# A scan in eight turns: loops written out as straight code, and four input splits moved into the first steps

## The diff under test

All eight turns become straight code on all five engines (SyncE included), so G is a plain number everywhere. The high and low splits of units 4 to 7 of the first sequence leave the stretch before the first turn and are done in steps 0, 2, 4 and 6 of turn 0; TensorE's wait for all 8 units before the first turn goes, and `proj_x` waits for the units that it reads (a wait that it has when `ahead(G)` holds). The condition on `x_bank` keeps the banks of turn 0 as they were. A new wait, semaphore or instruction of work isn't added.

```diff
-    ahead = lambda G: isinstance(G, int) and G == 0
-    new_seq = lambda G, n: isinstance(G, int) and NC * 2 * TURN_B <= NC * 2 * G + n < NC * 2 * TURN_B + NC
+    ahead = lambda G: G == 0
+    new_seq = lambda G, n: NC * 2 * TURN_B <= NC * 2 * G + n < NC * 2 * TURN_B + NC
...
     def turns(eng, step):
 
-        with eng.Fori(0, TURN_B - 1) as G:
-            for n in range(STEPS):
-                step(G, n, 0)
-        for G in (TURN_B - 1, TURN_B):
+        for G in range(TURNS):
             for n in range(STEPS):
                 step(G, n, G // TURN_B)
-        with eng.Fori(TURN_B + 1, TURNS - 1) as G:
-            for n in range(STEPS):
-                step(G, n, 1)
-        for n in range(STEPS):
-            step(TURNS - 1, n, 1)
...
-        return flat((psYo, psYd)[j]) if ahead(G) and q % 2 else psX[:, j, :]
+        return flat((psYo, psYd)[j]) if ahead(G) and q < 4 and q % 2 else psX[:, j, :]
...
@@ SyncE @@
-            with sp.Fori(0, TURN_B - 1) as G:
-                turn(G, 0)
-            turn(TURN_B - 1, 0)
-            turn(TURN_B, 1)
-            with sp.Fori(TURN_B + 1, TURNS - 1) as G:
-                turn(G, 1)
-            turn(TURNS - 1, 1)
+            for G in range(TURNS):
+                turn(G, G // TURN_B)
...
@@ ScalarE, in step, n even @@
                     y_high(G, n)
...
+                    if G == 0 and n < 2 * (UNITS - 4):
+                        unit_high(0, 4 + n // 2)
                     decay(G, n + 3, 0)
...
@@ ScalarE, before the first turn @@
-            for m in range(4, UNITS):
-                unit_high(0, m)
             turns(act, step)
...
@@ VectorE, in step @@
+                if G == 0 and n < 2 * (UNITS - 4) and even:
+                    unit_low(4 + n // 2)
                 add_out(G, n)
...
@@ VectorE, before the first turn @@
-            for m in range(4, UNITS):
-                unit_low(m)
             turns(dve, step)
...
@@ TensorE, before the first turn @@
             pe.wait_ge(rest_in, 48)
-            pe.wait_ge(xl_ok, UNITS)
             pe.wait_ge(g0_out, GT)
             pe.wait_ge(cleared, 6)
             turns(pe, step)
```

More of the change, by code:

```diff
@@ L1244, in turn @@
                     a = m + 2
-                    past = isinstance(G, int) and a >= SEGS and (G + 1) % TURN_B == 0
+                    past = a >= SEGS and (G + 1) % TURN_B == 0
                     gi = 0 if past else 2 * G + a // (SEGS // 2) - NG * sq
@@ L1260, in turn @@
                         load_x(nxt)
-                    if isinstance(G, int) and G == TURN_B - 1:
+                    if G == TURN_B - 1:
                         if gl == 1:
@@ L1266, in turn @@
                             keep_acc(k - 2)
-                    if isinstance(G, int) and G == TURN_B:
+                    if G == TURN_B:
                         if m < 2:
@@ L1463, in step @@
                     x_tok(G, n + 1)
-                    squares(G, n, 0 if isinstance(G, int) and G == TURN_B and n == 0 else sq)
+                    squares(G, n, 0 if G == TURN_B and n == 0 else sq)
                     decay(G, n + 2, 1)
                     y_high(G, n)
-                    if isinstance(G, int) and G == TURN_B - 1 and n >= NC:
+                    if G == TURN_B - 1 and n >= NC:
                         unit_high(1, n // 2 - NC // 2)
+                    if G == 0 and n < 2 * (UNITS - 4):
+                        unit_high(0, 4 + n // 2)
                     decay(G, n + 3, 0)
-                    if isinstance(G, int) and G == TURN_B and n == 2:
+                    if G == TURN_B and n == 2:
                         act.wait_ge(f_chain, 2)
@@ L1604, in add_out @@
                 a = acc[:, chunk(n - 1), :]
-                if isinstance(G, int) and G == TURN_B and 1 <= n <= NC:
+                if G == TURN_B and 1 <= n <= NC:
                     j = (n - 1) // 2
@@ L1656, in step @@
                         low_out(group(G, n) + 1, 1 - gpar(n), i)
-                if isinstance(G, int) and G == TURN_B - 1 and n >= NC and even:
+                if G == TURN_B - 1 and n >= NC and even:
                     unit_low(UNITS + n // 2 - NC // 2)
+                if G == 0 and n < 2 * (UNITS - 4) and even:
+                    unit_low(4 + n // 2)
                 add_out(G, n)
-                if isinstance(G, int) and G == TURN_B:
+                if G == TURN_B:
                     if n == 1:
```

## What the kernel has to compute

```python
zxbcdt = hidden_states @ W_in
z, xBC, dt = jnp.split(zxbcdt, [INTER, 2 * INTER + 2 * N], axis=-1)
xp = jnp.pad(xBC, ((0, 0), (K - 1, 0), (0, 0)))
xBC = sum((xp[:, k:k + Ls, :] * conv_w[k] for k in range(K))) + conv_b
x, Bt, Ct = jnp.split(jax.nn.silu(xBC), [INTER, INTER + N], axis=-1)
...
Y_diag = jnp.einsum('bcln,bcsn,bhcls,bcshp->bclhp', Cc, Bc, Lmat, xdt)
states = jnp.einsum('bcln,bhcl,bclhp->bchpn', Bc, decay_states, xdt)
...
Y_off = jnp.einsum('bcln,bchpn,bhcl->bclhp', Cc, states_in, state_decay)
y = (Y_diag + Y_off).reshape(Bsz, Ls, H, P) + x * D[None, None, :, None]
yf = y * jax.nn.silu(z)
...
return (yf * jax.lax.rsqrt(var + EPS) * norm_weight) @ W_out
```

## Where the time went without the edit

| | |
|---|---|
| time, median of 3 runs | 2616.74 us (2616.59 to 2617.74) |
| the profiled execution: time; span | 2617.49 us; 2615.7 us |
| granted TensorE clock, mean over the span | 0.968 of full speed |
| TensorE (PE) busy | 2376.2 us, 91% |
| VectorE (DVE) busy | 2127.3 us, 81% |
| ScalarE (ACT) busy | 1743.3 us, 67% |
| GpSimd (POOL) busy | 1623.4 us, 62% |
| instruction queues of the DMA (q8, q14) | 2.93 MB and 1.10 MB |
| TensorE's waits, 340 to 2600 us, before the transposes of x (psT, L1759), ended by "issue" | 7.3 us, 4 times, longest 2.1 |

### Profiler output for the unedited kernel

How to read it: one execution, slowest core, us unless ns; L and a number is a source line. 1 busy time by engine, 2 the same in 40 slices (tenths; PEclk the granted TensorE clock), 3 DMA queues, 4 the chain that set the end, 5 groups by cost and what they waited for, 6 DMA issues and landing times. The chain is left out here.

```text
span 2615.7 us, 61034 instructions
## 1 busy us (share of the span) xinstructions
PE 2376.2 (91%) x20923; PEld 1879.6 (72%) x20924; DVE 2127.3 (81%) x4187; ACT 1743.3 (67%) x3178; POOL 1623.4 (62%) x1442
## 2 busy tenths in 40 slices
PE   3627479999999999999999999999999999999997
PEld 3525467777777777777777777777777777777775
DVE  7785378887888878888889888888888788888886
ACT  1414367776777767777777777677777777777775
POOL 3127546666666666666666666667676666666664
PEclk9958789999999999999999999999999999999999
DMA  5828650000000000000012111100000000000002
GB/s 179 310 70 222 162 113 19 16 19 17 20 12 16 13 24 11 24 12 24 11 32 82 51 39 52 51 12 24 12 24 11 25 12 24 12 16 20 16 19 66
DMA packets 97763, 123.94 MB, mean 47 GB/s; under 512 B 13392, under 2 KB 73834, under 8 KB 97002
## 3 DMA queue, kind: packets, MB, share of 16 engines
q1 hardware_dynamic: 81414, 97.78, 11.7%
q0 software_dynamic: 10256, 13.11, 3.1%
q10 hardware_dynamic: 5780, 9.02, 1.2%
HBM read 83.56 MB, written 44.71 MB: 49 GB/s over the span
## 5 line engine op out<-in xcount | busy, mean ns | idle before, releaser
L1327 POOL TENSOR_TENSOR xdec<-xdt,gr 128x512 f32<-128x512 f32 x257 | 268.2, 1044 | 755.9 <-DVE xdt L1550 722.1
L1543 DVE SCALAR_TENSOR_TENSOR conv<-psX,gr,conv 128x256 f32<-128x256 f32 x1548 | 659.7, 477 | 40.4 <-ACT conv L1409 38.9
L1425 ACT ACTIVATE psSeg<-psSeg 128x512 f32<-128x512 f32 x516 | 300.4, 582 | 422.1 <-PE psSeg L1749 419.5
L1778 PEld LDWEIGHTS psYd<-xdt,dec 128*64 128x64 f32 x8192 | 262.0, 138 | 186.8 <-issue 186.8
L1564 DVE TENSOR_TENSOR dec<-psSeg,CBT_e 128x512 f32<-128x512 f32 x516 | 352.1, 682 | 16.6 <-ACT psSeg L1425 15.8
L1344 POOL TENSOR_TENSOR y<-y,zs 128x512 f32<-128x512 f32 x256 | 331.3, 1294 | 20.1
L1341 POOL TENSOR_TENSOR y<-y,xt 128x512 f32<-128x512 f32 x256 | 330.5, 1291 | 0.0
L1610 DVE TENSOR_TENSOR acc<-acc,psSO 128x256 f32<-128x256 f32 x241 | 101.1, 420 | 254.8 <-PE psSO L1813 254.8
L1778 PE MATMUL psYd<-xdt,dec 128*64 128x64 f32 x8192 | 297.9, 226 | 1.5 <-issue 1.5
L1409 ACT ACTIVATE conv<-psX,gr 128x256 f32<-128x256 f32 x516 | 276.6, 564 | 3.9 <-issue 1.8
L1331 POOL TENSOR_TENSOR xt<-xt,gr 128x512 f32<-128x512 f32 x257 | 268.3, 1044 | 0.0
(11 more groups left out here) (265 smaller groups left out, 5488.8 us busy)
## 6 DMA issues: line engine op xcount, KB each, us to landing
wexp<-in_w_expert SPq DMA_DIRECT2D x32, 384.0 KB, 4.4
wst<-in_L_attn_W_in ACTq DMA_DIRECT2D x16, 512.0 KB, 3.6
wst<-in_L_attn_W_out SPq DMA_DIRECT2D x16, 512.0 KB, 3.9
wst<-in_L_attn_W_in SPq DMA_DIRECT2D x16, 512.0 KB, 3.7
gr<-grp_dram SPq DMA_DIRECT2D x17, 272.0 KB, 2.8
grp_dram<-grp SPq DMA_DIRECT2D x1, 4352.0 KB, 14.4
odd_dram<-zrow SPq DMA_DIRECT2D x1, 4224.0 KB, 26.9
segL<-acs_dram SPq DMA_DIRECT2D x260, 12.0 KB
```

The lines of the kernel that those rows point to most:

```text
L1327: nc.gpsimd.tensor_tensor(xdec[n % 2][:, :, :], xdt[n % 2][:, :, :], per_head(n, 2), ALU.mult).then_inc(xdec_ok, 1)
L1425: nc.scalar.activation(psSeg[:, :, :], psSeg[:, :, :], ACT.Exp).then_inc(exp_ok, 1)
L1543: nc.vector.scalar_tensor_tensor(cacc[q % 2][:, j, :], x_bank(G, q, j)[:, k:k + SEG], const(q, j, k), cacc[q % 2][:, j, :], ALU.mult, ALU. ...
L1778: mm = nc.tensor.matmul(psYd[t0:t0 + P // 2, h, :], dec[(n // SG) % 2][:, n % SG, h, t0:t0 + P // 2], xdt[n % 2][:, h, :], start=True, sto ...
```

## Forecast, written ahead of the run

The prediction took TensorE, busy 91% of the span, to set the scan's time. From 2616.7 us it took 15 for the jumps, 2 for the loops' other share and 2 for turn 0's start: 2598 us, range 2589 to 2606.

## Measured

Run time went down by 0.77%.

The changed kernel takes 2596.53 us (median of 4 runs, 2595.37 to 2597.77) against 2616.66 us for the kernel before (4 runs): a ratio of 0.9923, 95% interval 0.9906 to 0.994. It is 20.1 us faster.

What follows compares the result with a forecast made beforehand.

Steps and rivals of the forecast that it cites:

- Three jumps at 4.9 us: At the loops' jumps back: each costs about 2.0 + 2.8 = 4.9 us of TensorE's time, three about 15.
- The start of turn 0: Before turn 0: TensorE idles 1.11 us, ScalarE's four casts (2.17 us) precede its first tap; about 2 us go.
- Two more us for the loops inside the turns: Of 30.6 us over the steady pace, jumps are half; of the rest 2 us were counted as the loops'.
- Nothing for the splits in the steps: Inside the steps: each split, 0.6 to 0.7 us on ScalarE and VectorE, precedes work waiting for TensorE; counted as nothing.
- the pipeline refills slowly: After a jump's stop: next transposes come 11.45 us after the last, where a step takes 8.63; 2.8 us per jump.
- ScalarE's stop: At the jump at 631 us: ScalarE stands still 1.99 us too, beside TensorE's 2.04 us.
- The other side: If straight code refilled at every turn's end, all seven boundaries would cost 4.9 us: 2635 us; slower had chance 0.03.

## Review

### Why the prediction was right

The forecast was 2598 us with 2589 to 2606 as the range; the time is 2596.5 us.

**The main cause.** The loops' three jumps back are gone, and they cost 15.0 us of the 20: 5.5, 6.0 and 3.5 us at the boundaries of turns 0 to 1, 1 to 2 and 5 to 6, read as the lead that TensorE's transposes gain there; at the four boundaries that were straight code before, the lead doesn't change. With all engines straight and the splits left ahead of turn 0 the kernel took 2600.6 us against 2615.3 for the old one beside it.

**Term by term.** Three jumps at 4.9 us, 15 in all: measured 15.0. The start of turn 0, 2 us for the four splits and casts in front of it: measured 2.1, but only 1.3 of it is that the first step begins earlier. The other 0.8 lie in step 0 itself, which took 8.9 us in place of 9.7: TensorE's clock, at half since before turn 0, was back after 2.4 us of the step where it had taken 4.0. The forecast had no such term. In the three other kernels whose clock had fallen as early (at 332.3 to 333.0 us, against 332.4 in the changed one), all with the splits ahead of turn 0, it was back at 356.1 to 356.9 us, in the changed one at 352.9; that the moved splits brought it back earlier is likely but wasn't tested by itself. Two more us for the loops inside the turns was a guess: 2.2 were gained there, but 0.9 of them in turns 3 and 4, which are straight code in both kernels, so the loops' share is 1.3 at most. Nothing for the splits in the steps: with them put back, the stretch from step 1 to step 28 of turn 0, which holds three of the four, was the same to 0.1 us. VectorE's splits were longer than the 0.6 to 0.7 us assumed (1.23 us the first, 0.82 the others), and still fitted in front of work that waited for TensorE. Left over are 1.1 us that the new run had gained before the scan's last preparation, where the kernels are alike, less 0.6 us after the last step.

**The step that missed.** The forecast took one jump as a stop of 2.0 us and then 2.8 us in which "the pipeline refills slowly", and priced all three by it. They are not alike, and there was more to them than a refill. At the first two TensorE stopped a second time in the midst of 32 equal matmuls (0.34 and 1.20 us), and its granted clock was at half (1.2 of 2.4 GHz) for 6.8 us. These jumps cost 5.5 and 6.0 us. At the third there was neither, and it cost 3.5 us. The sum came out at 15 by luck: two jumps dearer and one cheaper than the one that was measured average 5.0.

**Whose jump it is.** The forecast named ScalarE's stop too but leaned on TensorE's. With TensorE's turns straight and the other engines in loops, 4.2 to 4.3 us were still lost at each boundary and the time was 2611.8 us; with TensorE alone in loops it was 2615.7 us, no better than the 2615.3 of the old kernel beside it. TensorE's jump alone, VectorE's alone, and those of ScalarE, GpSimd and SyncE together each hold up the whole. Where the clock stayed whole, TensorE's cost 1.8 us, VectorE's 2.6 to 2.7, that of ScalarE with GpSimd and SyncE 1.8, and all five together 3.5. That is less than the sum of 6.2: the engines stop at about the same time, so that the stops overlap. And a jump with 3.4 us at half clock behind it cost some 1.5 to 1.7 us more (3.3 and 3.5 for 1.8, 4.2 for 2.7), one with 6.8 us at half 2.0 to 2.5 more with all engines in loops (5.5 and 6.0 for 3.5), and 4.0 to 4.4 more with TensorE alone (5.8 and 6.2 for 1.8), its second stop (0.81 and 1.62 us) included. So writing out the last engine brought the larger part: 15 us where that was TensorE (2615.7 to 2600.6), 10 where it was VectorE (2610.9 to 2600.6).

**The other side** did not come: straight code has no stop at a turn's end. At the boundary of turns 0 and 1 TensorE's transposes now follow each other at 8.33 us, as inside a turn.

**The price of the branch.** The Trainium skill's page "Advanced Engine Details and Errata", under Control Flow Timing, gives about 108 ns for a compare-and-branch. By that figure three jumps would be worth 0.3 us, an estimate. No run here times the branch alone, but the jumps cost far more: 15.0 us for three, with an engine standing 1.8 to 2.8 us at each. What costs is the standstill behind the branch. That instructions are fetched anew in each round is shown by the amounts: TensorE's queue brought 179 pieces with five of the eight turns in loops and 171 with none. That the stop is the wait for them is inferred: two pieces arrive on that queue at a jump when TensorE alone loops, one ahead of each of its two stops' ends, by 1.7 and 1.4 us. The same page of the Trainium skill, under ISA Cache, gives lines of 16 KB, 256 instructions; the trace agrees for TensorE's queue (2.80 MB in 171 pieces, 16.4 KB each), while the other instruction queue brings 8.2 KB a piece (1.10 MB in 134 in the kernel before).

**Open.** The costs of single jumps and the falls of the clock are read from one profiled execution of each kernel, while executions of one kernel with loops differ by 3.1 to 8.3 us. Why the clock fell at some jumps and not at others of nearly equal idle time wasn't settled. Of the 2.2 us inside the turns, 0.3 us each is gained between steps 11 and 12 of turns 0 to 2. That stretch is as much longer in every kernel in which VectorE loops and in none in which it doesn't; the cause wasn't looked for. Whether a loop short enough to need no fetching would be free of the stop wasn't tried, and GpSimd's and SyncE's jumps weren't separated from ScalarE's.

### What to carry to other kernels

A hardware loop with a long body, such as these 32 steps, whose instructions were fetched again in each round, held TensorE, VectorE and ScalarE 1.8 to 2.8 us each at every jump back, and the stops overlap. Price each jump by the steady mark of the bottleneck engine on both sides of it, not all of them by one, and look at the granted clock behind it. Write the loop out on all engines that are tied together by semaphores, or expect little: with TensorE alone left in its loops 13.8 of the 15.0 us stayed here, with VectorE alone 9.5. Setup work ahead of a loop can move into its first steps where it stands in front of an instruction that waits for the bottleneck engine anyway; here that cost nothing.

### What the runs showed of the hardware that was not expected

- At a jump back TensorE stood 2.0 to 2.1 us, VectorE 2.6 to 2.8, ScalarE 1.8 to 2.0, whichever of the others jumped too.
- An idle time of 2.0 to 3.1 us on TensorE was followed by half clock for 3.4 or 6.8 us at ten of the fifteen jumps in the five kernels that have any, and by no fall of the clock at the other five.
- A wait can be put down to the wrong engine at a jump: VectorE's 2.65 us were credited to ScalarE, whose work had been done for 1.58 us; with ScalarE on time the same gap, 2.63 us, read "issue".
